# Head projection joined to the first expert stage, head output inside the second expert stage

### What does this kernel compute?

```python
x = x + 0.5 * _L0_ffn_ref(_layernorm(x), ...)   # 32 routed experts of inner size 64, top 6 of 40
x = x + _L0_attn_ref(_layernorm(x), ...)        # 16 heads of size 8
x = x + 0.5 * _L0_ffn_ref(_layernorm(x), ...)   # the experts again
x = x + 0.5 * _L1_ffn_ref(_layernorm(x), ...)   # dense, hidden size 384
x = x + _L1_attn_ref(_layernorm(x), ...)
x = x + 0.5 * _L1_ffn_ref(_layernorm(x), ...)

def _L0_attn_ref(x, Wq, bq, Wk, bk, Wv, bv, Wo, bo):
    Q, K, V = ...                                # x @ W.T + b, split into heads
    scores = jnp.einsum('bqhd,bkhd->hbqk', Q, K)
    attn = jax.nn.softmax(scores, axis=1)        # over the batch
    heads = jnp.einsum('hbqk,bkhd->bqhd', attn, V).reshape(B, S, dm)
    return heads @ Wo.T + bo
```

### Which lines change?

The first expert stage and the head projection become one block: `Heads` reuses the buffers and PSUM banks of the expert stage, and the expert stage prepares the first tiles of the projection as if another expert tile followed. x is saved tile by tile during the expert stage. In the projection the row normalisation moves from VectorE to ScalarE, and VectorE takes the bias and the subtraction in one instruction that reads PSUM, in place of a biased copy made by ScalarE. The output of the heads becomes steps of the second expert stage's preparation: tiles 0 and 1 ahead of its first tile, and the tile two ahead in units 3 (cuts), 5 (three passes) and 6 (addition). Heads and x are loaded tile by tile. To make room, the cut parts of h have 6 slots in place of 8.

```diff
 class Shared:
 
 
-    HOLD = 8
+    HOLD = 6
     KEEP = 4
 
...
+    OUTPUT = dict(o_high=3, o_low=3, o_project=5, o_add=6)
+
+    def __init__(self, nc, k, m, sh, source, followed, heads=None):
         self.nc, self.k, self.sh, self.source, self.followed = nc, k, sh, source, followed
+        self.heads = heads
+        if heads is not None:
+            self.heads_in = [m.sb(f"heads_in{i}", [P, TILE], F32) for i in range(2)]
+            self.o_high = [m.sb(f"o_high{i}", [P, TILE], F32R) for i in range(2)]
+            self.o_low = [m.sb(f"o_low{i}", [P, TILE], F32R) for i in range(2)]
+            self.o_bank = [sh.y, sh.up[2]]
+            (self.heads_loaded, self.o_high_done, self.o_low_done, self.o_projected,
+             self.o_added) = m.sems("heads_loaded o_high_done o_low_done o_projected o_added")
         self.router = Router(nc, k, m, sh.norm, sh.route)
         (self.shared_done, self.share_done, self.share_copied, self.zero_done,
          self.x_loaded) = m.sems("shared_done share_done share_copied zero_done x_loaded")
@@ -619,6 +647,21 @@
                 prepare(s, t + 1, 1 - parity)
             elif self.ROUTE.get(s) == u and not beyond(t, 1):
                 prepare(s, t + 1, 1 - parity)
+            elif self.OUTPUT.get(s) == u and not beyond(t, 2):
+                prepare(s, t + 2, parity)
+
+    def output_bank(self, t):
+
+        return self.o_bank[t] if isinstance(t, int) and t < 2 else self.sh.bank
+
...
+    def sync_heads(self, sync):
+        for t in range(TILES):
+            wait(sync, self.heads_loaded, t * 16)
+            wait(sync, self.o_low_done, t - 1)
+            sync.dma_start(self.heads_in[t % 2][:, :],
+                           column(self.heads, t)).then_inc(self.heads_loaded, 16)
+            wait(sync, self.x_loaded, t * 16)
+            sync.dma_start(column(self.k.xT, t), column(self.source, t)).then_inc(self.x_loaded, 16)
 
...
+            if s == "o_high":
+                act.wait_ge(self.heads_loaded, (t + 1) * 16)
+                wait(act, self.o_projected, t - 1)
+                nc.scalar.activation(self.o_high[parity][:, :], self.heads_in[parity][:, :],
+                                     ACT.Copy).then_inc(self.o_high_done, 1)
+            elif s == "copy":
+                if self.heads is not None and not beyond(t, 0):
+                    act.wait_ge(self.o_added, t + 1)
...
-        for s, t in (("copy", 0), ("rows", 0), ("high", 0), ("copy", 1), ("exp", 0), ("rows", 1)):
+        if self.heads is not None:
+            steps += ("o_high",)
+            prepare("o_high", 0, 0)
+        prepare("copy", 0, 0)
+        if self.heads is not None:
+            prepare("o_high", 1, 1)
+        for s, t in (("rows", 0), ("high", 0), ("copy", 1), ("exp", 0), ("rows", 1)):
             prepare(s, t, t)
 
...
+            if s == "o_low":
+                pool.wait_ge(self.o_high_done, t + 1)
+                nc.gpsimd.tensor_tensor(self.o_low[parity][:, :], self.heads_in[parity][:, :],
+                                        self.o_high[parity][:, :],
+                                        ALU.subtract).then_inc(self.o_low_done, 1)
+            elif s == "deviation":
...
+            if s == "o_add":
+                dve.wait_ge(self.o_projected, t + 1)
+                dve.wait_ge(self.x_loaded, (t + 1) * 16)
+                nc.vector.scalar_tensor_tensor(column(k.xT, t), self.output_bank(t)[:, :],
+                                               k.biases[:, 3:4], column(k.xT, t), ALU.add,
+                                               ALU.add).then_inc(self.o_added, 1)
+            elif s == "moments":
...
+            if s == "o_project":
+                pe.wait_ge(self.o_low_done, t + 1)
+                pe.wait_ge(self.o_high_done, t + 1)
+                if not (isinstance(t, int) and t < 2):
+                    norm.wait_back(pe, t)
+                three_passes(nc, self.output_bank(t)[:, :], k.proj_part(3),
+                             (self.o_high[parity][:, :], self.o_low[parity][:, :])
+                             ).then_inc(self.o_projected, 1)
+            elif s == "turn":
...
+class Heads:
+
+
+
+    def __init__(self, nc, k, m, sh, before):
+        self.nc, self.k, self.sh, self.before = nc, k, sh, before
+        self.product, self.v_bank = (sh.gate, sh.up[0:2]), sh.up[2]
+        self.turned, self.rest = (sh.bank, sh.y), sh.gated[2:4]
+        self.thirds = [[m.sb(f"thirds{x}{i}", [P, 3, TILE], BF16) for i in range(2)] for x in "qk"]
+        self.v_done, self.v_added = m.sems("v_done v_added")
+        self.x_saved = m.sem("x_saved")
...
+        def save(t):
+            sync.wait_ge(self.sh.y_added, t + 1)
+            wait(sync, self.x_saved, t * 16)
+            sync.dma_start(column(k.x_dram, t), column(k.xT, t)).then_inc(self.x_saved, 16)
...
+        def first(t, x, parity):
+            act.wait_ge(self.qk_done[x], t + 1)
+            if isinstance(t, int):
+                wait(act, self.stored[x][parity], 48 * (t // 2))
+            else:
+                act.wait_ge(self.stored[x][parity], (t - parity) * 24)
+            nc.scalar.activation(self.thirds[x][parity][:, 0, :], self.product[x][parity][:, :],
+                                 ACT.Identity,
+                                 bias=k.biases[:, x:x + 1]).then_inc(self.first_done[x], 1)
+        def copy_in(t):
+            act.wait_ge(sh.y_added, t + 1)
+            norm.copy_in(act, TILES + t, t)
+        def tile(t, parity):
+            first(t, 0, parity)
+            if not beyond(t, 3):
+                copy_in(t + 3)
+            if not beyond(t, 1):
+                wait(act, self.v_done, t)
+                norm.cut_high(act, TILES + t + 1, 1 - parity, sh.route)
+            first(t, 1, parity)
+            if not beyond(t, 2):
+                norm.norm_rows_act(act, TILES + t + 2, parity, self.turned[parity])
+        self.before.last_high(act)
+        copy_in(2)
+        over_tiles_far(act, tile)
...
+        def tile(t, parity):
+            third(t, 0, parity)
+            third(t, 1, parity)
+            if not beyond(t, 3):
+                deviation(t + 3, 1 - parity)
+        def deviation(t, parity):
+            pool.wait_ge(norm.normed, TILES + t - 1)
+            norm.deviation(pool, TILES + t, parity)
+            norm.offset(pool, TILES + t, parity)
+        deviation(2, 0)
+        over_tiles_far(pool, tile)
...
+        def second(t, x, parity):
+            dve.wait_ge(self.first_done[x], t + 1)
+            wait(dve, self.third_done[x], t)
+            nc.vector.scalar_tensor_tensor(
+                self.rest[x][:, :], self.product[x][parity][:, :], k.biases[:, x:x + 1],
+                self.thirds[x][parity][:, 0, :], ALU.add,
+                ALU.subtract).then_inc(self.rest_done[x], 1)
+            dve.wait_ge(self.rest_done[x], t + 1)
+            nc.vector.tensor_copy(self.thirds[x][parity][:, 1, :],
+                                  self.rest[x][:, :]).then_inc(self.second_done[x], 1)
+        def tile(t, parity):
+            second(t, 0, parity)
+            if is_first(t):
+                self.before.add(dve, TILES - 1)
+            if not beyond(t, 1):
+                norm.cut_low(dve, TILES + t + 1, 1 - parity)
+            second(t, 1, parity)
+            dve.wait_ge(self.v_done, t + 1)
+            dve.wait_ge(self.x_saved, (t + 1) * 16)
+            dve.wait_ge(norm.x_copied, TILES + t + 1)
+            nc.vector.tensor_tensor(chunks(column(k.xT, t)), chunks(self.v_bank[:, :]),
+                                    k.bv_row[:, :].unsqueeze(1).broadcast_to([P, CH, P]),
+                                    ALU.add).then_inc(self.v_added, 1)
+            if not beyond(t, 3):
+                moments(t + 3, 1 - parity)
+        def moments(t, parity):
+            dve.wait_ge(norm.offset_done, TILES + t)
+            norm.moments(dve, TILES + t, self.turned[parity])
+            norm.aggregate(dve, TILES + t)
+        moments(2, 0)
+        over_tiles_far(dve, tile)
...
+        def tile(t, parity):
+            pe.wait_ge(norm.n_copied, TILES + t + 1)
+            pe.wait_ge(norm.n_high, TILES + t + 1)
+            pe.wait_ge(norm.n_low, TILES + t + 1)
+            if is_first(t):
+                pe.wait_ge(sh.silu_done, TILES * SLICES)
+            project(t, 0, parity)
+            if is_first(t):
+                for i in range(1, before.LAG):
+                    before.last_down(pe, i)
+                pe.wait_ge(sh.h_done, TILES * SLICES)
+                pe.wait_ge(before.share_copied, TILES)
+            if not beyond(t, 1):
+                norm.turn_back(pe, TILES + t + 1, 1 - parity, sh.route)
+            project(t, 1, parity)
+            wait(pe, self.v_added, t)
+            for c in range(CH):
+                part = nc.tensor.matmul(self.v_bank[:, c * P:(c + 1) * P],
+                                        norm.full[parity][:, c * P:(c + 1) * P],
```

(204 more changed lines are left out.)

142 lines of the change are left out of this document (22 added, 120 removed).

### What did one profiled run look like?

One profiled execution on the slowest core, in us unless ns is written; L12 is line 12 of the kernel. 1 busy time (PEld: TensorE's weight loads), 2 busy tenths in 40 slices (PEclk: granted clock), 3 DMA queues, 4 the chain that ended last, 5 costly groups with the idle time before them and its releaser, 6 DMA issues. The chain is left out here.

```text
span 3071.0 us, 77897 instructions
## 1 busy us (share of the span) xinstructions
PE 2635.5 (86%) x25776; PEld 2026.8 (66%) x25776; DVE 2524.7 (82%) x4228; ACT 1876.2 (61%) x3247; POOL 2164.3 (70%) x1419
## 2 busy tenths in 40 slices
PE   5999999976677777777777777499999999999998
PEld 3777777754455555555555555277777777777776
DVE  5777777768899999999999999377777776777776
ACT  4666666645456666565666656266666666666665
POOL 3666666646799999999999999556666666751256
PEclk9999999988899999999999999789999999999999
DMA  3000000025111111111111111200000000000001
GB/s 115 1 1 0 0 0 0 1 86 133 41 36 36 33 33 32 31 35 31 31 32 33 31 31 28 112 1 1 0 0 0 0 0 1 0 1 1 0 18 38
DMA packets 85574, 77.02 MB, mean 25 GB/s; under 512 B 62832, under 2 KB 71408, under 8 KB 83952
## 3 DMA queue, kind: packets, MB, share of 16 engines
q1 hardware_dynamic: 83360, 71.35, 8.3%
q10 hardware_dynamic: 2128, 4.62, 0.4%
HBM read 50.76 MB, written 25.17 MB: 25 GB/s over the span
## 5 line engine op out<-in xcount | busy, mean ns | idle before, releaser
L1499 POOL TENSOR_TENSOR heads_e<-heads_e,heads_inverse 128x2048 f32<-128x2048 f32 x256 | 1049.1, 4104 | 96.0 <-ACT heads_inverse L1464 92.3
L1472 ACT ACTIVATE heads_e<-heads_score 128x1024 f32<-128x1024 f32 x512 | 511.2, 1024 | 385.2 <-PE heads_score L1369 371.4
L1423 DVE TENSOR_REDUCE heads_top<-heads_score 128x64 fp32r<-128x1024 f32 x512 | 601.9, 1220 | 11.4 <-PE heads_score L1359 11.4
L1430 DVE TENSOR_REDUCE heads_total<-heads_e 128x128 f32<-128x2048 f32 x256 | 583.9, 2281 | 0.0
L709 POOL TENSOR_TENSOR late_h_low<-late_h,late_h_high 128x512 fp32r<-128x512 f32 x256 | 330.2, 1290 | 210.9 <-ACT late_h_high L634 210.4
L1369 PE MATMUL heads_score<-heads_top,heads_minus 128*128 128x512 f32 x1024 | 365.4, 450 | 132.0 <-DVE heads_top L1423 126.1
L709 POOL TENSOR_TENSOR moea_h_low<-moea_h,moea_h_high 128x512 fp32r<-128x512 f32 x256 | 330.3, 1290 | 208.7 <-ACT moea_h_high L634 208.0
L1382 PE MATMUL heads_heads<-heads_e,heads_values 128*32 128x128 f32 x8192 | 290.9, 281 | 114.5 <-ACT heads_heads_out L1454 112.4
L1369 PEld LDWEIGHTS heads_score<-heads_top,heads_minus 128*128 128x128 f32 x1024 | 160.9, 191 | 284.2 <-DVE heads_top L1423 265.1
L1359 PEld LDWEIGHTS heads_score<-heads_queries,heads_keys 128*128 128x128 bf16 x8192 | 266.8, 100 | 112.7 <-issue 75.3
L1359 PE MATMUL heads_score<-heads_queries,heads_keys 128*128 128x64 bf16 x8192 | 304.9, 196 | 32.3 <-DMA heads_queries<-thirds_q 18.4
(11 more groups left out here) (269 smaller groups left out, 6067.8 us busy)
## 6 DMA issues: line engine op xcount, KB each, us to landing
heads_keys<-thirds_k SPq DMA_DIRECT2D x512, 32.0 KB
heads_queries<-thirds_q SPq DMA_DIRECT2D x512, 32.0 KB
thirds_q<-heads_in_thirdsq SPq DMA_DIRECT2D x48, 128.0 KB, 2.3
thirds_k<-heads_in_thirdsk SPq DMA_DIRECT2D x48, 128.0 KB, 2.3
xT<-in_xT SPq DMA_DIRECT2D x16, 256.0 KB, 2.7
x_kept<-xT SPq DMA_DIRECT2D x1, 4096.0 KB, 13.3
heads_kept<-heads_heads_out SPq DMA_DIRECT2D x256, 16.0 KB
heads_out_heads<-heads_kept SPq DMA_DIRECT2D x4, 1024.0 KB, 14.1
```

The lines of the kernel that those rows point to most:

```text
L1423: nc.vector.tensor_reduce(top[half][:, :], score[slot][:, :].rearrange("p (b q) -> p q b", b=BATCH), AX.X, ALU.max).then_inc(top_done, 1)
L1430: nc.vector.tensor_reduce(total[slot % 2][:, :], e[slot][:, :, :, :].rearrange("p a q t -> p q a t"), AX.XY, ALU.add).then_inc(summed, 1)
L1472: nc.scalar.activation(e[c][:, :, half * HALF:(half + 1) * HALF, :], score[slot][:, :].rearrange("p (a t q) -> p a q t", a=BATCH // 2, t=2 ...
L1499: nc.gpsimd.tensor_tensor(e[piece][:, :, :, :], e[piece][:, :, :, :], inverse[piece % 2][:, :].unsqueeze(1).unsqueeze(3).broadcast_to([P, ...
```

### How fast was the old version?

| what | value |
|---|---|
| median of 3 runs | 3074.4 us |
| profiled execution: its time, its span | 3072.81 us, 3071.0 us |
| busy share of the span: PE, VectorE (DVE), ScalarE (ACT), GpSimd (POOL) | 86%, 82%, 61%, 70% |
| 100 to 400 us, first expert stage: PE busy, DVE, ACT, POOL | 298.0, 228.4, 197.2, 196.9 of 300 us |
| 720 to 740 us, head projection: PE, DVE, ACT, POOL, share of the DMA engines | 13.3, 18.3, 12.1, 13.4 of 20 us, 0.53 |
| 2300 to 2600 us, second expert stage: PE, DVE, ACT, POOL | 298.4, 225.2, 194.6, 196.8 of 300 us |
| row normalisation of the head projection on DVE (L360) | 21.9 us, 64 instructions |
| its two biased copies on ACT (L1136) | 11.0 us each, 16 instructions each |
| start of a gate product to the start of the up product after it (2209.29, 2209.99) | 0.70 us |

### What was expected?

VectorE was taken to be busy 92% of the projection and TensorE to bound the second expert stage. The terms -14 - 14 - 31 + 36 summed to -23 us, giving 3051 us, between 3022 and 3068.

### What happened to the run time?

The edit cost 1.5% of the run time.

The kernel after the change takes 3122.16 us (median of 4 runs, 3111.23 to 3125.13) against 3074.42 us before (3072.07 to 3076.8): a ratio of 1.0146, 95% interval 1.0123 to 1.0170, so it is 48 us slower. Its runs also spread over 14 us where those of before spread over 5 us. The profiled executions have spans of 3117.8 and 3071.0 us, 46.8 us apart.

The account below looks back on a forecast made before the run.

Parts of the forecast that it names:

- the sum: Whole kernel: -14 (first seam), -14 (projection), -31 (output stage), +36 (second expert stage), giving -23 us.
- three touched stretches: First seam and projection, output stage, second expert stage: the places where the forecast expected time to change.
- the two seams: First: expert stage to head projection, forecast -14 us; second: output stage between attention and second expert stage, -31 us.
- First seam and projection: Expert stage joined to head projection: -14 us at the seam and -14 us inside the projection.
- The 20.1 us that the forecast called a standstill: First seam: TensorE begins its last expert products at 644.3 and the first projection at 664.4, engines said to stand still.
- The tile of the projection: Head projection: 6.19 us a tile falls to 5.2 as VectorE hands normalisations, 1.37 us a tile, to ScalarE; -14 us.
- Output as steps of the expert stage: Output stage: 39.2 us from first load to the second expert stage's first copy becomes about 8 us; -31 us.
- Second expert stage: TensorE-bound stage gives back 2.6 us in each of 14 tiles, three more passes plus waiting; +36 us.
- the late cut of the heads: Second expert stage: cut ready about 2211.2, TensorE wants it at 2209.3; 1.9 us of waiting a tile.
- The way to a slower kernel that the forecast named: Second expert stage gives back 55 us, projection keeps 6.19 us a tile, output seam saves only 25 us: 3090 us.

### Why was the prediction wrong?

**The main cause was not in the sum at all.** The forecast named three touched stretches and gave the attention between the two seams, whose code is the same, no term and no reason for that; the attention lost 59.6 us: 1166.3 us before, 1225.9 after. TensorE stands still for 4.0 to 4.5 us at the start of 12 passes of its loop, while packets of instructions arrive (150 in the run instead of 42, nine more for each pause), and VectorE, which sets the pace there, waits 64.2 us for it instead of 6.1. The rewritten stages put the loop 82 instructions further into TensorE's stream. With 174 instructions added ahead of it, which complete the shift to 256, the attention took 1166.9 us and the changed kernel 3072.37 us instead of 3122.16; with 256 added it stayed slow (3128.29 us, a single run); and the old kernel with 82 added, and nothing else, grew from 3076.16 to 3104.77 us, its attention by 33 us. So the place of the loop in the instruction stream causes the pauses, and the attention's loss is larger than the 48 us of the whole result. The place does not settle how many passes pause: the loop paused 12 times in the changed kernel and 6 times in the old one at the same place.

The trace shows TensorE's granted clock falling with the pause. Busy time by stretches of 20 us, kernel after, the stretch ahead of a pause and the one with it; columns: length, PE, PEld, DVE, ACT and POOL busy (with instructions), granted clock, DMA share, GB/s.

```profile
900.00:920.00 20.00, 14.85 (x304) 10.76 (x304) 20.00 (x15) 11.12 (x18) 19.01 (x8) 1.00 0.15 36
920.00:940.00 20.00, 14.80 (x240) 10.89 (x240) 14.56 (x10) 9.50 (x14) 13.51 (x5) 0.83 0.08 19
```

VectorE loses 5.44 us of these 20. Over the attention it is 59.6 / 12 = 5.0 us a pause, more than the pause itself. One reason is that TensorE comes out of it at the lower of its two clock levels, 1.2 GHz: from 923.8 to 929.4 us the granted clock is 0.50, and the 32 score products right behind the pause take 1.93 us where those ahead of it took 1.11. No run separates this share from that of the standstill.

The Trainium skill's page "Runtime: NRT & Kernel Launch", section "Instruction fetch mechanics", says that TensorE holds 2048 instructions, filled in blocks of 16 KiB, 256 instructions, ahead in sequence, and that a taken branch whose target lies outside the current window of two blocks waits for a fetch. The packets of 16 KB and the return of the slow attention after a shift of 256 agree with the blocks. The window of two blocks does not agree: in the kernel before, a loop of 1321 instructions ran from 1040 to 1900 us without one packet of instructions. Why that loop has to fetch its start again at one place and not at another, the runs do not show.

**First seam and projection: right in kind, 24.5 us instead of 28.** The first projection was forecast 14 us earlier and came at 650.75 instead of 664.39, 13.6 us. (The 20.1 us that the forecast called a standstill still held expert products up to 647.94; the sum does not rest on that.) The tile of the projection was put at 5.2 us, down from 6.19, since VectorE hands the row normalisation to ScalarE; it measured (732.28 - 650.75) / 15 = 5.44 us, 11 us over 15 tiles instead of 14.

**Output as steps of the expert stage: right.** The first copy of the second expert stage was forecast 31 us nearer to the end of the attention; it comes 14.75 us after it instead of 46.3, 31.6 us less. From its own first load, at 1980.42, to that copy it takes 7.4 us, where about 8 were forecast.

**Second expert stage: right in mechanism, 43.3 us instead of 36.** The forecast was 0.70 us for three more passes and 1.9 us of waiting for the late cut of the heads, 2.6 us in each of 14 tiles. Three rows of ScalarE and TensorE, kernel after, show one such tile, from one routing exponential to the next:

```profile
2183.15 0.31 ACT L479 ACTIVATE late_route<-late_z 128x160 f32<-128x160 f32 x1
...
2189.08 0.50 PE L273 MATMUL late_bank<-late_o_high,proj_low 128*128 128x512 f32 x1 [1.63 <-POOL late_o_low L749]
...
2224.01 0.31 ACT L479 ACTIVATE late_route<-late_z 128x160 f32<-128x160 f32 x1
```

In the kernel before, a tile from one copy of the share to the next:

```profile
2187.17 0.60 ACT L661 ACTIVATE late_share<-late_route 128x512 f32<-128x512 f32 x1 [0.52 <-PE late_route L817]
...
2224.92 0.60 ACT L661 ACTIVATE late_share<-late_route 128x512 f32<-128x512 f32 x1 [0.52 <-PE late_route L817]
```

The tile takes 40.86 us instead of 37.75, 3.1 us more, 14 times. The wait for the cut is 1.63 us, 22.1 us over the 14 tiles. With the projection and the addition two units later (and the loop moved to its old place in both kernels) this wait is gone, the tile is 1.58 us shorter and the kernel 22.5 us faster, so a run shows that the late cut costs time; its exact price is blurred, since the wait for the routing grew by 5.6 us at the same time. What the forecast left out is that wait: 7.0 us over 12 tiles here, none in the kernel before. It fits VectorE's new addition of the output (0.75 us), which comes ahead of the routing that TensorE turns next; this is argued from the waits and not shown by a run of its own.

Taken together, the terms that were counted came to -24.5 - 31.6 + 43.3 = -12.8 us instead of -23; the attention's +59.6 us turned the sign. The way to a slower kernel that the forecast named (the expert stage giving back 55 us while the projection gains nothing) is not what happened: the stage gave back 43.3 us and the projection became faster.

### What carries over to other kernels?

When a change rewrites code ahead of a long loop, the unchanged loop is part of the change: compare its time, its engine's waits marked as issue and the packets of instructions before the new code is blamed. A shift of the stream by harmless instructions tells this apart in one run, and moving the loop back can be worth more than the edit: here it gave back 50 us, while the counted terms of the edit came to 12.8. When steps are put into a tightly bound stage, the unit in which an operand is ready, not that in which it is issued, decides: using it two units later took a 1.6 us wait off each tile.

### What did the hardware show that was not expected?

- A loop of 1321 TensorE instructions ran its 20 passes without a pause at one place (instruction 3652, or 256 further on). 82 instructions behind these places it paused: at 3734 in 12 passes of the changed kernel, in no regular order, and in every third pass of the old one, 6 in all (166.6 us from 1056.40 to 1222.95); at 3990 in 9 passes. The count of instruction packets goes with the pauses: 108, 54 and 82 more than in the kernel before, nine for each pause and one over in the last.
- The spread of the change's runs, 14 us, is as much as about three pauses; whether it comes from them is not shown.
- A TensorE instruction that holds two waits, both long met, is not free: from 174 to 256 of them the attention began 8.51 us later, 104 ns each. The first 174 cost 13.95 us, and 82 behind the projection of the old kernel 0.5 us; TensorE's last product there ends some 11 us before the attention's first load, so the first of them can hide in that gap.
